# The experts' first layer computed with its weights stationary and its output transposed, in a fused attention and mixture-of-experts kernel

### What does this kernel compute?

```python
h2 = rmsnorm(x, ln2_w)
top1 = jnp.argmax(h2 @ Wr + br, axis=-1).reshape(-1)
xt = h2.reshape(-1, DIM)                          # 2048 x 128
u = jnp.einsum('td,edf->tef', xt, W1) + b1        # 8 experts, 128 -> 512
u1, u2 = (u[..., :HID], u[..., HID:])             # HID = 256
act = u1 * jax.nn.sigmoid(u2)
y_all = jnp.einsum('teh,ehd->ted', act, W2) + b2  # 256 -> 128
y = jnp.take_along_axis(y_all, top1[:, None, None], axis=1)[:, 0, :]
...
x = x + s * g                                     # s: first attention, g: silu of (attention + experts)
```

### Which lines change?

The first layer is turned around. For each tile, four blocks of 128 weight columns of W1 are each the stationary operand, and the 128 tokens move. The result has features on the partitions and tokens in the columns, so the gated activations need no transpose before the second layer: stage "ut" and its copy on ScalarE go, and "y" of tile j-1 follows "up" of tile j in the same step. The bias product is split into four as well, with the bias as stationary operand. The PSUM bank of "up" alternates between 4 and 5. The factor 0.5 moves to the copy of the output, and b2 is doubled once in the prologue. W1 is no longer loaded at once: the SP engine reads each tile's expert number and fetches that expert's 256 KB by a DMA of its own into a ring of four, and the DMA of tile k is released when "up" of tile k-4 is done.

```diff
@@ -35,6 +35,7 @@
 NT = S // P + NE - 1
 ROW = P + 1
 YRING = 4
+WRING = 4
 LAG = 2
 RING = 8
 NBUF = 3
@@ -159,7 +160,7 @@
 MOE_AT = {}
 for k in range((NT + BPC - 1) // BPC):
     MOE_AT.setdefault(MOE0 - 3 + 4 * k, []).append(("E", k))
-for j in range(NT + 2):
+for j in range(NT + 1):
     MOE_AT.setdefault(MOE0 + j, []).append(("M", j))
 LN_AT = {}
 for k in range(NC):
@@ -194,11 +195,9 @@
         for name, k in works(n):
             if name == "M":
                 if k < NT:
-                    out.append((("up", k), 4, "D"))
-                if 1 <= k <= NT:
-                    out.append((("ut", k - 1), 5, "A"))
-                if k >= 2:
-                    out.append((("y", k - 2), 7, "D"))
+                    out.append((("up", k), 4 + k % 2, "D"))
+                if k >= 1:
+                    out.append((("y", k - 1), 7, "D"))
             elif (name, k) in [w for ws in FRONT_AT.values() for w in ws]:
                 out.append(((name, k), (4, 5, 7)[free % 3], "A" if name in ("X", "AV") else "D"))
                 free += 1
@@ -335,7 +334,7 @@
         EQ = vf[:, P:P + NT * NE].rearrange("p (j e) -> p j e", j=NT)
         LG = vx[:, 0:4 * T * NE].rearrange("p (a t e) -> p a t e", a=4, t=T)
         TE = vx[0:PARTS * NE, 4 * T * NE:4 * T * NE + NT * P // 2].bitcast(BF16).rearrange("p (j n) -> p j n", j=NT)
-        W1S = flat(QA, 2).rearrange("p (e n) -> p e n", e=NE)
+        W1T = flat(QA, 2)[:, 0:WRING * 4 * P].rearrange("p (a n) -> p a n", a=WRING)
         W2S = flat(KA, 2)[:, 0:2048].rearrange("p (e m n) -> p e m n", e=NE, m=2)
         XG = flat(KA, 2)[:, 2048:2048 + 3 * CH].rearrange("p (a n) -> p a n", a=3)
         XS = flat(QA, 0)[:, 0:NT * ROW].rearrange("p (t n) -> p t n", t=NT)
@@ -344,7 +343,6 @@
         LNT = k0[:, 1024:1024 + S]
         SG = FC[:, 0, :].rearrange("p (a n) -> p a n", a=2)
         UA = FC[:, 1, :].rearrange("p (a n) -> p a n", a=2)
-        UT = FC[:, 2, :].rearrange("p (a n) -> p a n", a=2)
         YS = FC[:, 3, :].rearrange("p (a n) -> p a n", a=YRING)
         XR = VA[:, 0, :, :, :].rearrange("p t h n -> p t (h n)")
         prf = PR[:, :, :, :].rearrange("p a b c -> p (a b c)")
@@ -426,6 +424,7 @@
         s_mv = sem("tokens_moved")
         s_xs = sem("expert_tokens_loaded")
         s_moe = sem("expert_weights_loaded")
+        s_wt = [sem(f"tile_weights_loaded_{a}") for a in range(WRING)]
         s_yi = sem("output_rows_ready")
         s_us = sem("expert_sigmoid_ready")
         s_y = [sem(f"expert_output_stored_{a}") for a in range(YRING)]
@@ -549,12 +548,19 @@
                                  ZERO[:, :].unsqueeze(1).broadcast_to([P, NT, ROW])).then_inc(s_zd, 16)
                 if name == "experts":
                     sp.wait_ge(s_sc, 2 * at(FFN_SLOT + 1, 0))
-                    sp.dma_start(W1S, W1).then_inc(s_moe, 16)
                     sp.dma_start(W2S, W2).then_inc(s_moe, 16)
                 if name == "tokens":
                     sp.wait_ge(s_mv, 16 * T)
                     sp.wait_ge(s_sc, 2 * (at(NG - 2, LAST[2]) + 1))
                     sp.dma_start(XS, XGD.rearrange("(j p) n -> p j n", p=P)).then_inc(s_xs, 16)
+                if name == "weights":
+                    if k == 0:
+                        sp.wait_ge(s_eid, 1)
+                    if k >= WRING:
+                        filled(sp, ("up", k - WRING))
+                    e = sp.value_load(EID[0:1, k:k + 1], min_val=0, max_val=NE - 1)
+                    sp.dma_start(W1T[:, k % WRING, :], W1[:, bass.ds(e, 1), :].rearrange("p a n -> p (a n)"))\
+                      .then_inc(s_wt[k % WRING], 16)
                 if name == "x":
                     sp.wait_ge(s_pv, at(NG - 1, 0))
                     sp.dma_start(XR, xv).then_inc(s_xr, 16)
@@ -563,6 +569,7 @@
             events += [(n + 1, "shift", k) for n, ws in SHIFT_AT.items() for _, k in ws]
             events += [(at(1, 20), "biases", 0), (at(FFN_SLOT + 1, 2), "experts", 0), (SCATTER + 10, "tokens", 0),
                        (at(NG - 1, 7), "x", 0)]
+            events += [(MOE0 + max(k - WRING, -6), "weights", k) for k in range(NT)]
             for _, name, k in sorted(events):
                 event(name, k)
 
@@ -712,8 +719,8 @@
                     k = first_at[n]
                     power(ST[:, 5, tiles(k)], ST[:, 4, tiles(k)], BPC, s_v4, k + 1, s_d4)
                 for w, j in MOE_AT.get(n, ()):
-                    if w == "M" and j >= 2:
-                        i = j - 2
+                    if w == "M" and j >= 1:
+                        i = j - 1
                         if i == 0:
                             gp.wait_ge(s_yi, 1)
                         read(gp, ("y", i))
@@ -833,13 +840,7 @@
                         filled(act, ("up", k))
                         if k >= 2:
                             read(act, ("up", k - 2))
-                        act.activation(SG[:, k % 2, :], PS[:, 4, HID:2 * HID], ACT.Tanh, scale=0.5).then_inc(s_us, 1)
-                    if 1 <= k <= NT:
-                        i = k - 1
-                        filled(act, ("ut", i))
-                        if i >= 2:
-                            filled(act, ("y", i - 2))
-                        act.activation(UT[:, i % 2, :], PS[:, 5, 0:2 * P], ACT.Copy, scale=0.5).then_inc(s_ra, 1)
+                        act.activation(SG[:, k % 2, :], PS[:, BANK["up", k], HID:2 * HID], ACT.Tanh, scale=0.5).then_inc(s_us, 1)
 
             for n in range(END):
                 for p in range(2):
@@ -983,30 +984,28 @@
                     if j == 0:
                         pe.wait_ge(s_eid, 1)
                         pe.wait_ge(s_bs, 16 * PARTS)
-                        pe.wait_ge(s_moe, 32)
+                        pe.wait_ge(s_moe, 16)
                     e = pe.value_load(EID[0:1, j:j + 1], min_val=0, max_val=NE - 1)
                     experts.append(e)
                     free(("up", j))
+                    pe.wait_ge(s_wt[j % WRING], 16 * (j // WRING + 1))
                     read(pe, ("E", j // BPC))
-                    pe.matmul(PS[:, 4, :], TE[:, j, :], B12[:, 0:4 * P], start=True, stop=False)
-                    pe.matmul(PS[:, 4, :], XG[:, j // BPC % 3, j % BPC * P:(j % BPC + 1) * P],
-                              W1S[:, bass.ds(e, 1), :].rearrange("p a n -> p (a n)"),
-                              start=False, stop=True).then_inc(s_fl, 1)
-                if 1 <= j <= NT:
+                    bank = PS[:, BANK["up", j], :]
+                    for m in range(4):
+                        pe.matmul(bank[:, m * P:(m + 1) * P], B12[:, m * P:(m + 1) * P], TE[:, j, :],
+                                  start=True, stop=False)
+                        last = pe.matmul(bank[:, m * P:(m + 1) * P],
+                                         W1T[:, j % WRING, m * P:(m + 1) * P],
+                                         XG[:, j // BPC % 3, j % BPC * P:(j % BPC + 1) * P], start=False, stop=True)
+                    last.then_inc(s_fl, 1)
+                if j >= 1:
                     i = j - 1
-                    free(("ut", i))
-                    read(pe, ("up", i))
-                    for m in range(2):
-                        last = pe.transpose(PS[:, 5, m * P:(m + 1) * P], UA[:, i % 2, m * P:(m + 1) * P], ID)
-                    last.then_inc(s_fl, 1)
-                if j >= 2:
-                    i = j - 2
                     bank = PS[:, 7, 0:P]
                     free(("y", i))
-                    read(pe, ("ut", i))
+                    read(pe, ("up", i))
                     pe.matmul(bank, TE[:, i, :], B12[:, 4 * P:5 * P], start=True, stop=False)
                     for m in range(2):
-                        last = pe.matmul(bank, UT[:, i % 2, m * P:(m + 1) * P],
+                        last = pe.matmul(bank, UA[:, i % 2, m * P:(m + 1) * P],
                                          W2S[:, bass.ds(experts[i], 1), m, :].rearrange("p a n -> p (a n)"),
                                          start=False, stop=m == 1)
                     last.then_inc(s_fl, 1)
@@ -1406,15 +1405,15 @@
                     if k < NT:
                         dve.wait_ge(s_us, k + 1)
                         if k >= 2:
-                            filled(dve, ("ut", k - 2))
-                        dve.scalar_tensor_tensor(UA[:, k % 2, :], SG[:, k % 2, :], 1.0, PS[:, 4, 0:HID],
+                            filled(dve, ("y", k - 2))
+                        dve.scalar_tensor_tensor(UA[:, k % 2, :], SG[:, k % 2, :], 1.0, PS[:, BANK["up", k], 0:HID],
                                                  ALU.add, ALU.mult).then_inc(s_rd, 1)
-                    if k >= 2:
-                        i = k - 2
+                    if k >= 1:
+                        i = k - 1
                         filled(dve, ("y", i))
                         if i >= YRING:
                             dve.wait_ge(s_y[i % YRING], 16 * (i // YRING))
```

(3 more changed lines are left out.)

### What did one profiled run look like?

One profiled execution on the slowest core, in us unless ns is written; L12 is line 12 of the kernel. 1 busy time (PEld: TensorE's weight loads), 2 busy tenths in 40 slices (PEclk: granted clock), 3 DMA queues, 4 the chain that ended last, 5 costly groups with the idle time before them and its releaser, 6 DMA issues.

```text
span 950.0 us, 27727 instructions
## 1 busy us (share of the span) xinstructions
PE 813.8 (86%) x11935; PEld 367.2 (39%) x11935; DVE 538.3 (57%) x1149; ACT 614.8 (65%) x699; POOL 233.1 (25%) x357
## 2 busy tenths in 40 slices
PE   3243688998999999999999998898986997999994
PEld 2120233443444444443444443444432343434443
DVE  5442232677777666766577776657768674212215
ACT  1132389876887788889777886676644675545562
POOL 6779311022102112210211120102201621123221
PEclk9995599998999999999999999999988899979998
DMA  3110135123103000100300030002100121000003
GB/s 90 31 38 20 38 104 166 55 65 56 14 2 93 12 3 19 48 3 2 95 11 2 9 95 2 1 2 71 67 1 1 49 65 46 10 12 16 12 21 89
DMA packets 28895, 36.54 MB, mean 38 GB/s; under 512 B 5710, under 2 KB 23534, under 8 KB 28518
## 3 DMA queue, kind: packets, MB, share of 16 engines
q1 hardware_dynamic: 27382, 31.93, 11.4%
q0 software_dynamic: 1248, 2.57, 0.8%
q10 hardware_dynamic: 144, 0.27, 0.1%
HBM read 24.25 MB, written 10.24 MB: 36 GB/s over the span
## 4 chain that ended last, share of the span: by engine, by line
PE 69%; DVE 12%; ACT 7%; POOL 6%; issue 5%; DMA 0%; POOLq 0%; ACTq 0%; DVEq 0%
PE PS L967 22%; PE PS L947 21%; PE PS L914 12%; ACT PR L854 6%; POOL HS L599 6%; DVE MP L1274 4%; PE PS L992 3%; PE PS L976 2%; PE PS L1009 2%; PE PS L918 1%; PE PS L991 1%; PE PS L1032 1%; PE PS L1000 1%; DVE OT L1294 1%; DVE FC L1211 1%
## 5 line engine op out<-in xcount | busy, mean ns | idle before, releaser
L1274 DVE TENSOR_REDUCE MP<-PS 128x1 f32<-128x512 f32 (+3 forms) x640 | 375.8, 609 | 149.4 <-PE PS L914 89.9
L947 PE MATMUL PS<-QA,KA 72*32 72x512 bf16 (+7 forms) x5120 | 343.6, 361 | 15.4 <-ACT PR L854 10.1
L854 ACT ACTIVATE PR<-PS 128x1024 f32<-128x1024 f32 (+1 forms) x288 | 266.0, 974 | 106.3 <-PE PS L947 105.3
L854 ACT ACTIVATE PR<-PS,QKM 128x1024 f32<-128x1024 f32 (+1 forms) x288 | 291.0, 1063 | 58.3 <-PE PS L947 56.4
L967 PE MATMUL PS<-PR,VA 128*32 128x512 f32 (+3 forms) x2560 | 296.5, 549 | 22.8 <-POOL PR L653 22.6
L914 PE MATMUL PS<-KA,QA 72*32 72x512 bf16 (+3 forms) x2560 | 231.7, 356 | 18.1 <-DVE MP L1274 17.0
L653 POOL TENSOR_SCALAR_AFFINE_SELECT PR<-PR 128x256 f32<-128x256 f32 x256 | 100.7, 409 | 526.0 <-ACT PR L854 522.0
L947 PEld LDWEIGHTS PS<-QA,KA 72*32 72x32 bf16 (+1 forms) x5120 | 116.4, 98 | 173.3 <-ACT PR L854 84.4
L914 PEld LDWEIGHTS PS<-KA,QA 72*32 72x32 bf16 x2560 | 68.8, 96 | 125.4 <-DVE MP L1274 81.3
L967 PEld LDWEIGHTS PS<-PR,VA 128*32 128x32 f32 x2560 | 74.7, 114 | 77.8 <-issue 43.5
L918 PE MATMUL PS<-CM,IDB 128*32 128x128 bf16 x1024 | 57.3, 221 | 0.0
(11 more groups left out here) (173 smaller groups left out, 460.0 us busy)
## 6 DMA issues: line engine op xcount, KB each, us to landing
QA<-q_parts SPq DMA_DIRECT2D x96, 96.0 KB
KA<-k_parts SPq DMA_DIRECT2D x48, 96.0 KB
QA<-in_W SPq DMA_DIRECT2D x1, 2048.0 KB, 8.8
q_parts<-QA SPq DMA_DIRECT2D x4, 384.0 KB, 3.7
q_parts<-KA SPq DMA_DIRECT2D x4, 384.0 KB, 4.0
expert_tokens<-ZERO SPq DMA_DIRECT2D x1, 1483.5 KB, 11.3
QA<-expert_tokens SPq DMA_DIRECT2D x1, 1483.5 KB, 7.4
KA<-k_shared SPq DMA_DIRECT2D x48, 24.0 KB
```

The lines of the kernel that those rows point to most:

```text
L854: act.activation(PR[:, (2 * n + p) % RING, :, 0:w], PS[:, 2 * p:2 * p + 2, 0:w], ACT.Exp, **({"bias": QKM[:, 0:1]} if ffn else {})).then_i ...
L947: last = pe.matmul(PS[r:r + STRIP, hh, start:start + CH - q0], KA[0:rows, b, kb // BPC, 0 if ffn else hh, key:key + STRIP], QA[0:rows, b, ...
L1274: dve.reduce_max(MP[:, BPC * (HG * (qb // BPC) + hh) + qb % BPC, kc:kc + 1], PS[:, 4 + u % 2, 0:item_width(item)], AX).then_inc(s_mr, 1)
```

### How fast was the old version?

| quantity | value |
|---|---|
| time, median of 3 runs | 949.48 us (949.16 to 951.52) |
| the profiled execution's own time | 951.7 us, span 950.0 us, mean granted TensorE clock 0.942 |
| TensorE busy (matmuls) | 813.8 us, 86% of the span |
| TensorE weight loads | 367.2 us, 39% |
| ScalarE busy | 614.8 us, 65% |
| VectorE busy | 538.3 us, 57% |
| GpSimd busy | 233.1 us, 25% |
| HBM read, written | 24.25 MB, 10.24 MB |

### What did the forecast say?

TensorE was taken to bound the last slot: 1.60 us a tile removed, 1.92 added, so 0.32 more, 7.4 us for 23 tiles, about 8 with slower clock. Forecast 957.3 us, range 950.5 to 963.

### Did it help?

Change in run time: +2.8%.

The changed kernel takes 974.44 us (median of 9 runs, 969.94 to 978.74) against 949.0 us (10 runs, 946.15 to 951.52). The ratio is 1.0278, with a 95% interval of 1.0254 to 1.0303. That is 25 us slower, outside the predicted range. The profiled execution took 968.33 us, with a span of 966.6 us, 16.6 us more than the profiled execution before. An execution more than 1.5% above the fastest of its kernel counts in a median but not in a ratio, so the two can differ by some tenths of a per cent.

A forecast was written before the change was run, and what follows sets the result against it.

The forecast's parts named there:

- TensorE bounds the stage: Last slot, where the change acts: TensorE is busy for all 20 us of a window, and the chain runs through it alone.
- The copy that ScalarE no longer does: Last slot: ScalarE, busy 12.96 us of the 20 us window, is off the path, so removing its copy does not count.
- The bias products, 0.16 us each: First layer of each tile: four bias products, priced by the second layer's own at 0.16 us, add 0.64 us.
- The four float32 products, 1.28 us: First layer of each tile: four products of 128 moving columns add 1.28 us, priced by the second layer's two in 0.64.
- No wait for the fetched weights: Each tile's 256 KB is fetched four steps ahead, some 17 us; a 2 MB load landed in 8.8 us, so no wait.
- The clock, for which the sum had 0.6 us: Parts of the stage run slower, at 0.73 in one window, which makes 7.4 us at full clock about 8 us.
- The prediction's way to a faster kernel: Bias products hide weight loads, 0.06 us each: a tile costs 1.52 us, 0.08 less; with one window at full clock, 943 us.

### Why was the prediction wrong: a float32 product beside a 24-row product is dearer than in a row of its own kind?

**The main cause.** On TensorE a product of 24 rows (the biases) next to float32 products of 128 rows makes the passage between them dear: neither the 24-row product's weight load nor the first load of the float32 product behind it starts ahead of its own product. The changed kernel does this passage four times in a tile's first layer where the old one did it once. One bias product and one float32 product take 0.16 + 0.42 us together at full clock, four times 2.32 us, where the old bias product, first layer and transposes took 1.60: 0.72 us more a tile and 16.6 of the 25 us. When the bias product is given 104 rows of zeros and nothing else changes, they take 0.06 + 0.28 us inside a tile, both layers of a tile take 2.23 us instead of 3.10 (20 us for 23 tiles), and the whole kernel takes 940.5 us instead of 975.4 (on two chips; 0.9928 of the old kernel's time instead of 1.0288). That doesn't make the change a gain: with the same rows of zeros the old kernel takes 936.1 us, 4.4 us less than the changed one.

**TensorE bounds the stage: right.** It was busy for all of a 20 us window before and after. The copy that ScalarE no longer does (12.96 us busy in such a window, then 9.51) bought nothing that shows.

**The bias products, 0.16 us each: right.** This was taken from the second layer's own bias product in the same place. The four in the chain after are 0.16 each. The prediction did not ask why 128 columns take half as long as 512 (0.32 us); a quarter would be streaming alone. With 128 rows the same product takes 0.06 us, so 0.10 of the 0.16 are the passage.

**The four float32 products, 1.28 us: wrong, and this is the step that failed.** The prediction priced them by the second layer, whose two products (four records) take 0.64 us, so 0.32 each. They took 0.42 each, 1.68 in all, since each stands alone between two bias products. A group of records pays once, whatever its length. Two records cost 0.42 us and four cost 0.64, so a further record costs 0.11 and the group itself about 0.20. The second layer's row held that 0.20 once for two products; four groups of two hold it four times. One group of eight would by this estimate cost 1.08. The term was 0.40 us a tile too small, 9.2 us for 23 tiles. With it the sum is 0.72 us a tile and 16.6 us for 23 tiles. The two profiled executions differ by 16.6 us as well (spans of 950.0 and 966.6 us), but the exact match is partly luck: 15.2 us of it lie behind the start of the expert stage and 1.4 ahead of it. With only the order changed, so that a tile has two such groups of four records instead of four groups of two, the first layer took 1.81 us instead of 2.32 and the kernel 958.2 us.

**No wait for the fetched weights: right.** A fetch of 256 KB landed in 2.8 us, SP waited for TensorE and never the other way around, and with 19 of the 23 fetches left out the kernel took 975.0 us, against 975.4 with all of them.

**The clock, for which the sum had 0.6 us: too small, and not settled.** The medians differ by 25.4 us, and 16.6 us of it are the products; with that term right the prediction would have stood at 966 to 967 us. The rest of 9 us isn't in the pair of profiles, since these executions are not typical: the old kernel's (951.7 us) is 2.7 us above its median, and the changed kernel's (968.3 us) is 6.1 us below its own and faster than all nine timed ones. In these two profiles the expert stages lost the same to the clock:

```profile
793.90:923.10 129.20, 120.27 (x970) 54.03 (x970) 27.13 (x96) 71.62 (x109) 30.73 (x41) 0.91 0.07 21
```

```profile
795.30:937.50 142.20, 133.56 (x1106) 74.27 (x1107) 26.39 (x96) 63.01 (x84) 30.76 (x41) 0.92 0.19 56
```

The first is the kernel before from the stage's first product to its last, the second the changed kernel. At 0.91 of 129.2 us and 0.92 of 142.2 us both miss 11 to 12 us of clock. Two other profiles, of the changed kernel once more (974.4 us) and with 19 fetches left out (975.4 us), are as long as its median. From the stage's first product to the end they take 171.3 us, as the first one does, and all that they are longer by, 6 to 7 us, lies ahead of the changed stage and in unchanged code: at 612 to 650 us the granted clock was 0.78 instead of 0.96. In the stage itself the clock often halves after TensorE has waited in the middle of it. Changed kernel (with the idle time before the line in brackets), and the window behind it:

```profile
846.81 0.63 PE L1086 MATMUL PS<-CON,KA 128*128 128x128 f32 x4 [2.09 <-DVE KA L1446]
```

```profile
848.00:856.00 8.00, 8.00 (x43) 0.57 0.14 41
```

TensorE stood for 2.09 us, and in the 8 us behind the granted clock is 0.57, so most of them ran at 1.2 GHz. It does not always fall: in the old kernel with only its second layer's bias product moved, TensorE had the same two waits and ran at 1.00 in the 13 us behind each. With the waits removed by an earlier start of the layernorm's scales the stage ran at 1.00 (old kernel) and 0.99 (changed kernel), and the distance between the two kernels was still 22.8 us. In their profiles 18.1 us of it lie behind the start of the stage, near the 16.6 of the products, and 4.8 us ahead of it. So nothing shows that these waits hold the other 9 us. Where the clock is low differs from profile to profile, in the old kernel too: from the stage's first product to the end it took 156.1 us, and 147.7 with only its second layer's bias product moved, at the same median time. What chooses the low stretches, and whether the change makes them more frequent, stays open.

**What would have made it faster.** The prediction's way to a faster kernel was that bias products hide their weight loads as the score products do, which it read as 0.06 us each from 0.98 us for 16. With 24 rows they did not; with 128 rows they took 0.06 us, and the float32 products 0.28. That the figure came out is luck: a score product by itself takes 0.36 us (mean), and 16 fit in 0.98 because they run side by side. The condition was depth, which the prediction did not name. Even then the change is no gain over the old kernel with the same zeros: a tile takes 2.23 us against 1.95, and if the second layer's bias product had its zeros too (0.24 us less), about 0.04 us more than the old one, by an estimate from these rows.

**When a weight load runs ahead.** A load's own record hardly depends on the rows: it is 0.09 us with 24 rows and 0.10 with 128. The page "TensorE: Matmul & The Clock Gate" of the Trainium skill, section "LDWEIGHTS (loading the stationary operand)", says that a weight load takes a time set by its columns and not by its rows, and the trace agrees. What set the time here is when the load starts. With 24 rows beside 128 the loads start at most 0.01 us ahead of their own products; with 128 rows on both sides they start 0.11 us (bias) and 0.06 us (float32) ahead, in the time of the product before. That this is why the passage costs less is read from these starts; the runs changed the rows, not the loads alone. The same page of the Trainium skill, section "The mechanism", says that a load is pulled ahead of running products when its row group doesn't conflict with theirs or when it goes to the background weight buffer, and in its list that loads overlap running products only when the row groups differ. The sentence of the list alone doesn't fit these runs, since the loads that ran ahead used all 128 rows, like the products before them. The measurement decides; no record here shows which buffer a load went to.

### What carries over to other kernels?

Price a matmul by a row that has the same neighbours, not only the same shape: a product of 24 rows between products of 128 rows is paid at its own start and at theirs, and splitting it into pieces that alternate with them multiplies that. Where a short contraction (a bias, a mask) alternates with full-depth products, pad it to the full depth with zeros, or group the products of one depth. Here zeros alone took 0.44 us a tile off the old kernel (10.1 us by the rows, 10.8 measured) and 0.87 us off the changed one (20 us by the rows; the time fell by 35, and the rest goes with the clock rather than with the products). Then compare like with like: a padded change against a padded kernel. Short waits of a full TensorE can cost more than their length when the clock halves behind them: moving one small chain of scales a step ahead gave 14.5 us, where the waits became 6.2 us shorter in all. And when a profile is to explain a median, look where it stands among the timed executions; here one was 2.7 us above its median and the other 6.1 below.

### What did the runs show of the hardware?

- At full clock a bfloat16 product of 24 rows and 128 columns takes 0.16 us of TensorE ahead of a float32 product of 128 rows, and 0.06 us with 128 rows of which 104 are zero. The float32 product behind it falls from 0.42 to 0.28 us. More rows were faster.
- Of two bias products of 24 rows next to each other the second doesn't pay the passage: the second layer's bias product took 0.06 us right behind another one, and 0.16 us behind a float32 product.
- The rows are not all of it. Behind the products with the values, which have 128 rows but 32 columns, the first bias product of a tile took 0.16 us with 128 rows too.
- A change of number format between products of 128 rows cost little: a float32 product took 0.28 us behind a bfloat16 product and 0.22 us behind a float32 transpose.
- A wait of 2.09 us in a full TensorE in the middle of the expert stage was followed by the half clock in most cases (0.57 in the 8 us behind one), but not in all (1.00 in the 13 us behind two others).
- 256 KB fetched for each tile by its own DMA, at up to 69 GB/s in a window of 20 us, slowed nothing that could be measured: the kernel took 975.4 us with all 23 fetches and 975.0 with four.
